# The scores and the down projection of a transformer layer in three f32r products instead of one fp32 product

**Profiler page.** How to read it: one execution, slowest core, us unless ns; L and a number is a source line. 1 busy time by engine, 2 the same in 40 slices (tenths; PEclk the granted TensorE clock), 3 DMA queues, 4 the chain that set the end, 5 groups by cost and what they waited for, 6 DMA issues and landing times.

```text
span 305.2 us, 6126 instructions
## 1 busy us (share of the span) xinstructions
PE 292.0 (96%) x2109; PEld 270.5 (89%) x2109; DVE 246.9 (81%) x459; ACT 206.3 (68%) x484; POOL 147.5 (48%) x115
## 2 busy tenths in 40 slices
PE   8579899999999999999999999999999999999896
PEld 2468788999998999999999999999999999999794
DVE  3899897959979587978979677987988767997945
ACT  3789968869446877568465886668464886848441
POOL 1697998393591536035391615234292534335030
PEclk9979999999999999999999999999999999999999
DMA  7993452023030010122030020132030001120231
GB/s 218 346 311 102 168 141 81 1 71 70 5 71 2 1 55 18 39 69 62 9 71 0 0 51 20 34 71 52 19 71 0 0 25 46 34 71 26 48 71 35
DMA packets 23247, 19.72 MB, mean 65 GB/s; under 512 B 3008, under 2 KB 21952, under 8 KB 23232
## 3 DMA queue, kind: packets, MB, share of 16 engines
q1 hardware_dynamic: 23232, 19.53, 24.1%
HBM read 18.22 MB, written 1.31 MB: 64 GB/s over the span
## 4 chain that ended last, share of the span: by engine, by line
PE 78%; DVE 13%; DMA 6%; issue 2%; ACT 1%; POOL 0%; SPq 0%; DVEq 0%
PE banks L1005 20%; PE banks L1007 19%; PE banks L1006 19%; PE banks L1170 8%; PE banks L1121 6%; PE banks L1084 4%; DMA inv_row<-inverse_rows 3%; DMA inverse_rows<-row_inv_t 2%; DVE rot L737 1%; DVE rot L738 1%; DVE qt L739 1%; DMA x_sb<-in_L_attn_x_dram 1%; DVE p L694 1%; DVE wv_lo L680 1%; DVE neg_max L757 1%
## 5 line engine op out<-in xcount | busy, mean ns | idle before, releaser
L374 POOL TENSOR_TENSOR qt<-qt,rot 128x512 f32<-128x512 f32 x32 | 41.0, 1287 | 57.6 <-DVE qt L739 57.6
L391 POOL TENSOR_TENSOR ot_lo<-heads_t,ot_hi 128x512 fp32r<-128x512 f32 x30 | 38.6, 1288 | 40.6 <-ACT ot_hi L512 40.6
L772 DVE TENSOR_TENSOR pt_lo<-banks,pt_hi 128x512 fp32r<-128x512 f32 x48 | 32.2, 681 | 17.6 <-ACT pt_hi L505 17.6
L482 ACT ACTIVATE p<-banks,neg_max 128x256 f32<-128x256 f32 x64 | 29.7, 490 | 18.6 <-DVE neg_max L757 18.6
L1005 PE MATMUL banks<-xt_hi,wq_hi 128*128 128x256 f32 x128 | 37.1, 290 | 3.1 <-POOL wq_lo L363 2.4
L1005 PE MATMUL banks<-wo_hi,ot_hi 128*128 128x256 f32 x128 | 37.6, 294 | 0.3 <-DVE ot_lo L806 0.3
L505 ACT CAST pt_hi<-banks 128x512 fp32r<-128x512 f32 x48 | 28.3, 597 | 12.1 <-PE banks L1121 11.8
L1007 PE MATMUL banks<-xt_hi,wq_lo 128*128 128x256 f32 x128 | 36.3, 283 | 0.0
L1006 PE MATMUL banks<-xt_lo,wq_hi 128*128 128x256 f32 x128 | 36.3, 283 | 0.0
L1007 PE MATMUL banks<-wo_hi,ot_lo 128*128 128x256 f32 x128 | 35.9, 281 | 0.0
L1006 PE MATMUL banks<-wo_lo,ot_hi 128*128 128x256 f32 x128 | 35.9, 281 | 0.0
(11 more groups left out here) (132 smaller groups left out, 934.9 us busy)
## 6 DMA issues: line engine op xcount, KB each, us to landing
inv_row<-inverse_rows SPq DMA_DIRECT2D x16, 512.0 KB, 5.0
x_sb<-in_L_attn_x_dram SPq DMA_DIRECT2D x4, 256.0 KB, 5.9
wd<-in_L_ffn_w_gate_dram SPq DMA_DIRECT2D x2, 512.0 KB, 6.0
inv_row<-in_L_attn_w_aq_dram SPq DMA_DIRECT2D x2, 512.0 KB, 8.4
wd<-in_L_ffn_w_down_dram SPq DMA_DIRECT2D x1, 1024.0 KB, 5.0
stage<-in_L_attn_w_ao_dram SPq DMA_DIRECT2D x2, 512.0 KB, 5.2
out_dram<-x_sb SPq DMA_DIRECT2D x3, 256.0 KB, 2.2
p<-in_L_attn_w_ak_dram SPq DMA_DIRECT2D x1, 512.0 KB, 4.3
```

Of the source, the lines that this page charges most:

```text
L374: pool.tensor_tensor(target, target, rot[:, i], ALU.add).then_inc(rope_done, 1)
L391: pool.tensor_tensor(ot_lo[:, t], heads_t[:, t], ot_hi[:, t].bitcast(F32), ALU.subtract).then_inc(o_ready, 1)
L482: e = act.activation(p1[:, h], s1[:, h // 2, h % 2 * T:(h % 2 + 1) * T], ACT.Exp, bias=neg_max[:, 1, h:h + 1], accum_out=row_sum[:, g % 2, ...
L772: dve.tensor_tensor(pt_lo[:, j], tp[(5 * g + j) % 2].rearrange("p (h q) -> p h q", h=H), pt_hi[:, j].bitcast(F32), ALU.subtract).then_inc( ...
```

**Starting point.**

| what | us |
|---|---|
| median of 3 runs | 306.96 (306.79 to 308.29) |
| profiled execution: its own time | 306.97 |
| profiled execution: span | 305.2 |
| TensorE matmuls busy, of the span | 292.0 (96%) |
| VectorE busy | 246.9 (81%) |
| ScalarE busy | 206.3 (68%) |
| GpSimd busy | 147.5 (48%) |
| busy between 45 and 135 us: TensorE, VectorE, ScalarE, GpSimd | 89.82, 74.20, 62.57, 46.04 |
| TensorE busy in the first 45 us | 36.24 |
| TensorE waits there for GpSimd's low parts of the weights `wq_lo`, `wu_lo` | 2.4 and 1.5 |

**Task.**

```python
xn = layernorm(x)
q = rope(einsum('bim,ghmd->bghid', xn, w_aq))
k = rope(einsum('bim,gmd->bgid', xn, w_ak))
v = einsum('bim,gmd->bgid', xn, w_av)
s = einsum('bghid,bgjd->bghij', q * D ** -0.25, k * D ** -0.25)
p = softmax(where(i < j, s - 1e30, s))
attn = einsum('bghid,ghdm->bim', einsum('bghij,bgjd->bghid', p, v), w_ao)
h = silu(xn @ w_gate) * (xn @ w_up)
h = keep_two_largest_of_four(h)
out = x + attn + h @ w_down
```

**Patch.** The scores of all groups but the first of batch 0, for both halves of the queries, and the down projection become three f32r products. For that ScalarE and GpSimd make high and low parts of all queries, of the kept hidden values, and in batch 0 of the down weights (there VectorE takes some of the low parts of weights). The high and low buffers lie over other buffers. The weights are loaded and split in smaller pieces straight into the places of their low parts, the first batch's projections issue the products that need only high parts first, the values of batch 0 are computed right after its keys, in the scores' banks, and the orders of calls on all engines are changed. The core of the diff:

```diff
-    UNSPLIT = G - 1
+    UNSPLIT = 1
...
+    HI_ON_SCALAR = [K1_W, V1_W, K0_W, V0_W, GATE00_W, Q01_W, Q00_W, GATE01_W, UP00_W, UP01_W, GATE11_W,
+                    GATE10_W, Q1_W, O0_W, D0_W, UP11_W, O2_W, UP10_W, Q2_W, Q3_W, O1_W, D1_W, O3_W]
+    LO_ON_VECTOR = [K1_W, V1_W, K0_W, Q00_W, Q01_W, Q1_W, D0_W, UP01_W, UP10_W, O1_W, Q3_W, D1_W, O2_W]
+    LO_ON_POOL = [V0_W, GATE00_W, UP00_W, GATE11_W, GATE01_W, GATE10_W, Q2_W, O0_W, UP11_W, O3_W]
...
-        wd = sb("wd", [P, A, R, M])
+        wd_hi, wd_lo = sb("wd_hi", [P, A, R, M], F32R), sb("wd_lo", [P, A, R, M], F32R)
...
-        kt_hi, kt_lo = sb("kt_hi", [P, G, T], F32R), sb("kt_lo", [P, G, T], F32R)
+        kt_hi, kt_lo = sb("kt_hi", [P, G, T], F32R), sb("kt_lo", [P, G, T], F32R, over="kt")
         qt = sb("qt", [P, H, T])
-        q1 = sb("q1", [P, 2, H, P], F32R)
-        q1_hi, q1_lo = q1[:, 0], q1[:, 1]
+        q_hi, q_lo = sb("q_hi", [P, H, T], F32R), sb("q_lo", [P, H, T], F32R, over="qt")
...
+        hid_hi, hid_lo = sb("hid_hi", [P, R, T], F32R, over="mag"), sb("hid_lo", [P, R, T], F32R, over="hid")
...
-            def queries_low(it, g):
-                wait_count(pool, query_hi_ready, it, G, g + 1 - UNSPLIT)
-                pool.tensor_tensor(q1_lo, qt[:, :, P:T], q1_hi.bitcast(F32), ALU.subtract).then_inc(query_ready, 1)
+            def q_low(it, g, tiles=range(TT)):
+                for t in tiles:
+                    rows = slice(t * P, (t + 1) * P)
+                    wait_count(pool, query_hi_ready, it, G * TT, (g - UNSPLIT) * TT + t + 1)
+                    pool.tensor_tensor(q_lo[:, :, rows], qt[:, :, rows], q_hi[:, :, rows].bitcast(F32), ALU.subtract
+                                       ).then_inc(query_ready, 1)
+
+            def hidden_low(it, a, tiles=range(TT)):
+                n = it * A + a
+                for t in tiles:
+                    pool.wait_ge(kept_hi_ready, n * TT + t + 1)
+                    rows = slice(t * P, (t + 1) * P)
+                    pool.tensor_tensor(hid_lo[:, :, rows], hid[:, :, rows], hid_hi[:, :, rows].bitcast(F32), ALU.subtract
+                                      ).then_inc(down_ready, 1)
...
             def batch(it):
+                heads_low(it - 1, 2, (0,))
                 rotary_sums(it, 0)
-                heads_low(it - 1, 2, (0,))
                 keys_low(it)
                 rotary_sums(it, 2)
                 heads_low(it - 1, 2, (1,))
-                queries_low(it, 0)
+                q_low(it, 0)
+                hidden_low(it - 1, 1)
+                heads_low(it - 1, 3, (0,))
                 rotary_sums(it, 4)
-                heads_low(it - 1, 3, (0,))
-                queries_low(it, 1)
+                q_low(it, 1)
                 heads_low(it - 1, 3, (1,))
                 rotary_sums(it, 6)
                 heads_low(it, 0, (0,))
-                queries_low(it, 2)
+                q_low(it, 2)
                 heads_low(it, 0, (1,))
+                hidden_low(it, 0)
                 rotary_sums(it, 8)
-                queries_low(it, 3)
-                heads_low(it, 1)
+                heads_low(it, 1, (0,))
+                q_low(it, 3)
+                heads_low(it, 1, (1,))
...
+            def hidden_high(it, a, tiles=range(TT)):
+                n = it * A + a
+                act.wait_ge(kept_ready, n + 1)
+                for t in tiles:
+                    rows = slice(t * P, (t + 1) * P)
+                    act.copy(hid_hi[:, :, rows], hid[:, :, rows]).then_inc(kept_hi_ready, 1)
...
-            def queries_high(it, g):
+            def q_high(it, g, tiles=range(TT)):
                 wait_count(act, rope_done, it, ROPE, 2 * (g + 2))
-                act.copy(q1_hi, qt[:, :, P:T]).then_inc(query_hi_ready, 1)
+                for t in tiles:
+                    rows = slice(t * P, (t + 1) * P)
+                    act.copy(q_hi[:, :, rows], qt[:, :, rows]).then_inc(query_hi_ready, 1)
...
+            def open_banks():
+                pe.wait_ge(warm_ready, 1)
+                pe.matmul(s0, warm[:, 0:P], warm[:], start=True, stop=True).then_inc(banks_open, 1)
...
-            def project(it, use, hi, lo):
+            def project(it, use, hi, lo, pieces_of):
 
                 for i in range(2):
                     bank_free(it, use + i)
+                    if isinstance(it, int):
+                        heads = [(c, h) for h in range(2) for c in range(KC)]
+                        piece_high(pe, pieces_of[i])
+                        for c, h in heads:
+                            pe.matmul(pj[i][:, h * T:(h + 1) * T], hi(c, 2 * i + h), xt_hi[:, c],
+                                      start=(c, h) == (0, 0), stop=False, skip_group_check=True)
+                        wait_count(pe, xt_ready, it, KC, KC)
+                        for c, h in heads:
+                            pe.matmul(pj[i][:, h * T:(h + 1) * T], hi(c, 2 * i + h), xt_lo[:, c],
+                                      start=False, stop=False, skip_group_check=True)
+                        piece_split(pe, pieces_of[i])
+                        for c, h in heads:
+                            last = pe.matmul(pj[i][:, h * T:(h + 1) * T], lo(c, 2 * i + h), xt_hi[:, c],
+                                             start=False, stop=(c, h) == (KC - 1, 1), skip_group_check=True)
+                        last.then_inc(pj_full, 1)
+                        continue
...
             def scores(it, g, tiles=(0, 1)):
-
+                unsplit = isinstance(it, int) and it == 0 and g == 0
                 if 0 in tiles:
-                    if isinstance(it, int) and it == 0 and g == 0:
-                        pe.wait_ge(const_ready, 1)
-                    wait_count(pe, rope_done, it, ROPE, 2 * (g + 1) + 1)
-                    laid = not isinstance(it, int) or it * G + g > 0
-                    if laid:
-                        wait_count(pe, mask_ready, it, G * TT, g * TT - 1)
+                    wait_count(pe, mask_ready, it, G * TT, g * TT + 1)
+                    if unsplit:
+                        wait_count(pe, rope_done, it, ROPE, 2 * (g + 1) + 1)
                     else:
-                        pe.matmul(s0.rearrange("p (h k) -> p h k", h=H), ident_b[:], over_heads(causal_b[:], H),
-                                  start=True, stop=False)
+                        wait_count(pe, key_ready, it, 2, g // 2 + 1)
+                        wait_count(pe, query_ready, it, G * TT, (g - UNSPLIT) * TT + 1)
                     for h in range(H):
-                        if h == 2:
-                            wait_count(pe, rope_done, it, ROPE, 2 * (g + 2))
-                        last = pe.matmul(s0[:, h * P:(h + 1) * P], qt[:, h, 0:P], kt[:, g, 0:P],
-                                         start=False, stop=(h == H - 1), skip_group_check=laid)
+                        heads = s0[:, h * P:(h + 1) * P]
+                        if unsplit:
+                            if h == 2:
+                                wait_count(pe, rope_done, it, ROPE, 2 * (g + 2))
+                            last = pe.matmul(heads, qt[:, h, 0:P], kt[:, g, 0:P], start=False, stop=(h == H - 1),
+                                             skip_group_check=True)
+                        else:
+                            last = product(heads, q_hi[:, h, 0:P], q_lo[:, h, 0:P], kt_hi[:, g, 0:P],
+                                           kt_lo[:, g, 0:P], False, h == H - 1, shared=True)
                     last.then_inc(s_full, 1)
                 if 1 in tiles:
-                    laid = not isinstance(it, int) or it * G + g > 0
-                    if laid:
-                        wait_count(pe, mask_ready, it, G * TT, g * TT)
-                    split = not isinstance(it, int) or it * G + g >= UNSPLIT
-                    if split:
-                        wait_count(pe, key_ready, it, 2, 2)
-                        wait_count(pe, query_ready, it, G, g + 1 - UNSPLIT)
+                    wait_count(pe, mask_ready, it, G * TT, g * TT + 2)
+                    if not unsplit:
+                        wait_count(pe, key_ready, it, 2, g // 2 + 1)
+                        wait_count(pe, query_ready, it, G * TT, (g - UNSPLIT) * TT + 2)
                     for i in range(2):
-                        diagonal = s1[:, i].rearrange("p (h k) -> p h k", k=T)[:, :, P:T]
-                        if not laid:
-                            pe.matmul(diagonal, ident_b[:], over_heads(causal_b[:], 2), start=True, stop=False,
-                                      skip_group_check=True)
                         for h in range(2):
                             heads = s1[:, i, h * T:(h + 1) * T]
-                            if split:
-                                last = product(heads, q1_hi[:, 2 * i + h], q1_lo[:, 2 * i + h], kt_hi[:, g], kt_lo[:, g],
-                                               False, h == 1, shared=True)
-                            else:
+                            if unsplit:
```

(123 more changed lines are left out.)

491 lines of the change are left out of this document (262 added, 229 removed).

**Estimate beforehand.** The prediction took TensorE to bound the kernel: 306.96 - 4.7 (down projection) - 0.5 (second score tiles) - 2.5 (start) + 1.0 (new waits) gives about 300.3 us. It said 299.8 us, range 294.5 to 305.

**After the run.** Change in run time: +4.8%.

| | before | after |
|---|---|---|
| time, median of 4 runs side by side (range) | 306.88 us (306.77 to 308.29) | 322.08 us (321.75 to 322.45) |
| ratio, 95% interval | | 1.0485 (1.0452 to 1.0518) |
| span of the profiled execution | 305.2 us | 320.6 us |

The forecast was 299.8 us, in a range from 294.5 to 305. The kernel became slower by 15.2 us.

What follows compares the result with a forecast made beforehand.

Steps and rivals of the forecast that it cites:

- TensorE bounds the middle of the run: Between 45 and 135 us TensorE is busy 89.82 of 90 us, so work taken from it there shortens the run.
- The down projection gives 4.7 us: Down projection: 64 groups of three f32r products at 0.36 us replace fp32 matmuls at 0.43 each, saving about 4.7 us.
- First score tiles, between 2.6 us won and 4.5 lost, taken as zero: First score tiles, 15 groups: twelve f32r products of 128 columns take 0.72 to 1.19 us against 0.89 for four fp32 matmuls.
- New waits, 1 us: First score tiles and down products now wait for a cast and a GpSimd subtraction, priced at 1 us.
- GpSimd fits at 65%: About 43 us of new low parts on GpSimd raise it from 48% to some 65%, which fits on average.
- The start gives 2.5 us: First 45 us, TensorE idle almost 9: values right behind keys, smaller pieces and high parts first win back about 2.5 us.
- the 0.5 us for the second score tiles of batch 0: Second score tiles of two groups of batch 0: 8 matmuls get the same f32r exchange, saving about 0.5 us.
- A way to the slower side through 128-column products: First score tiles: if f32r products of 128 columns run no faster than fp32, 27 us more, about 327 us; slower 0.11.

**Why the prediction was wrong.**

**The main cause.** The kernel became slower, 322.08 us after 306.88, and most of that comes from the first score tiles (128 queries against 128 keys) in f32r. With these alone put back to four fp32 matmuls, the rest of the change kept, it took 312.45 us: they cost 9.6 of the 15.2 us. With the third of their three products left out, and its low part still made and waited for, it took 317.0 us. The stretches of the profiled executions (us, cut where each batch begins) show where:

| | before | after | third product left out | first tiles in fp32 |
|---|---|---|---|---|
| batch 0 | 71.57 | 79.65 | 76.52 | 76.55 |
| batch 1 | 70.25 | 72.98 | 71.95 | 70.92 |
| batch 2 | 69.86 | 72.48 | 71.14 | 69.89 |
| batch 3 and the rest | 93.52 | 95.49 | 95.69 | 93.64 |

Taken in this order, the 9.6 us have two parts.

- *The third product, about 5 us.* An f32r product follows the last one by 0.11 us at 64, at 128 and at 192 columns alike, and by 0.12 at 256. Twelve took 1.38 us where the four fp32 matmuls took 0.89. The same number of products in the kernel before, on operands that lay ready, lengthened its span by 4.1 us, about 1 us a stretch, which is their price without any wait for high and low parts. In the changed kernel the middle batches gave back 1.0 and 1.3 us without the third product, and batch 0 3.1 us; there the lower level of TensorE's clock also ended at 40 us instead of 44.4, so that this is in part the clock. The rule of the Trainium skill ("TensorE: Matmul & The Clock Gate", section "LDWEIGHTS (loading the stationary operand)") that loading the stationary operand takes about its columns over 1.2, in ns, gives an estimate of 107 ns for its 128 columns at any width of the moving operand. The measured 0.11 us agrees with it at the upper clock level; at the lower one (granted clock 0.50 from 37.0 to 42.3 us) the products were 0.21 us apart at 128 and at 256 columns, twice the rule's figure, and the measurement decides. No run here varied the stationary operand, so what sets the floor isn't shown.
- *The high and low parts, about 4.5 us.* That is what is left from 317.0 to 312.45 us, with equal time on TensorE (290.1 and 289.7 us busy). By the table it lies behind batch 0. With the third product left out TensorE waited there for low parts made on GpSimd, 1.5 us for those of the queries and 1.2 us for those of the hidden values; with the first tiles in fp32 neither wait shows. GpSimd's work in the second batch went from 30.9 to 43.2 us after the change, and in the chain that ended last its share went from 0 to 29%, TensorE's from 78 to 19%. These waits are 2.7 us of this part; the rest of it wasn't isolated.

Point by point:

- *TensorE bounds the middle of the run, and whatever is taken from it shortens the run as long as the others deliver in time.* This failed, and it bore the whole sum. TensorE was busy for 89.82 of 90 us, but a chain through VectorE was as long, though VectorE was busy for only 74.20. With three of four down projection matmuls left out, TensorE had 14.8 us less work and the two middle batches lasted 70.44 and 69.86 us, as before (70.25 and 69.86). TensorE waited 14.8 us instead, for the two banks of the projections, which VectorE empties when it rotates the queries. A full engine didn't show that taking from it would pay.
- *The down projection gives 4.7 us.* Nearly half of that was already a wrong price: 0.43 us per fp32 matmul was read from a group of four at the end of the run; in the loop eight take 3.27 us (0.41 each) against 2.94 for the 24 products, 2.6 us in all 64. The rest fell to the point above: the down projection's products alone, on ready operands, made the kernel 308.36 us after 306.73, not faster.
- *First score tiles, between 2.6 us won and 4.5 lost, taken as zero.* The row that was nearest, transposes of the same 128 columns at 0.10 us each, gave the slow end, and the products came in beyond it: 0.49 us more for each of 15 groups, 7.3 us by their starts on TensorE, of which the span showed 4.1 us when the operands lay ready. Even the middle of the range was a loss of about 1 us, and the only row of that width stood at its slow end.
- *New waits, 1 us; GpSimd fits at 65%.* It was busy for 57%, so it did fit. But an average didn't price latency: a score tile now stands behind a rotation, a cast on ScalarE and a subtraction of 1.39 us on GpSimd, and TensorE's idle time in the second batch went from 0.07 to 1.92 us.
- *The start gives 2.5 us.* At 30 us TensorE had been busy for 26.26 us instead of 22.52, as forecast in kind. In the next 15 us it was busy for 9.87 instead of 13.72. It waited 3.1 us until VectorE had multiplied a hidden tile out of the bank that the transposed probabilities needed, and 2.0 us for a low part of the probabilities on VectorE, and after a stretch with 1.17 of 6.30 us busy the granted clock was 0.51, the lower level of 1.2 GHz, from 34 to 44 us. The sum had the gain and not the new order's waits.
- *The sum and the slower side.* The terms give 300.3 us; the 0.5 us from there to 299.8 had no reason, and the 0.5 us for the second score tiles of batch 0 wasn't measured alone. A way to the slower side through 128-column products was named, at 0.22 us each and 327 us. The products took half of that; at 0.11 us they already lose, and the rest came from the waits. That 322.08 us lies near 327 is chance.

**What stays open.** With the first score tiles in fp32 the kernel is still 5.6 us above 306.88, nearly all in the first batch, whose end comes 5.0 us later. Mending the order of VectorE's work there and keeping TensorE busy brought the second batch forward by 1.6 us and the time down by 1.05; cutting five splits of weights on VectorE brought it forward by 1.1 and the time down by 0.5; in the changed kernel, filling TensorE's gap, with the clock held at 2.4 GHz, brought it forward by 1.9 and the time down by 0.6. These times were taken in different sets of runs, in which the kernel before moved by up to 0.7 us, so only the first may be more than noise. The three may overlap, and the rest, some 3.4 us of the first batch, wasn't separated.

**What to carry to other kernels.**

An engine that is busy all the time may share the limit with a chain on another engine, here through the two banks that one fills and the other empties: before a saving on it is counted, look for what would release its next instruction, or leave work out and see whether the period moves. Three f32r products replace an fp32 matmul at a gain only where the columns are many; here 256 gained little and 128 lost, since each product has a floor. A split into high and low parts in front of a matmul is priced by its place in the order, cast and subtraction one after the other, and not by the share of the engine that does it.

**What the runs showed of the hardware that was not expected.**

The floor per f32r product: 0.11 us at 64, 128 and 192 columns at the upper clock level, and 0.21 us at 128 and at 256 columns at the lower one. For a stream of weight loads and matmuls of 128 columns, the Trainium skill ("TensorE: Matmul & The Clock Gate", section "Back-to-back issue gap") states about 81 ns each; the f32r products here took 110, and the measurement decides.

An operation of VectorE can wait for one of GpSimd. The same comparison twice in the changed kernel, first with GpSimd idle, then begun while GpSimd subtracts (start, us):

```profile
155.82 0.69 DVE L874 TENSOR_TENSOR beats<-mag 128x512 bf16<-128x512 f32 x1
...
201.83 1.66 POOL L394 TENSOR_TENSOR q_lo<-qt,q_hi 128x512 fp32r<-128x512 f32 x1 [0.37 <-ACT q_hi L574]
...
202.26 1.77 DVE L874 TENSOR_TENSOR beats<-mag 128x512 bf16<-128x512 f32 x1
```

It took 1.77 instead of 0.69 us and ended 0.54 us after the subtraction. In the changed kernel four of the eight such comparisons took about 1.77 us, in the kernel before one. In the second batch this comparison and two other operations of the same step took 2.6 us more than before, of the 3.2 us by which VectorE's work there grew. The Trainium skill ("SBUF — State Buffer", section "🔬 SBUF: two separate sides") says that an operation of VectorE with two inputs in SBUF and one of GpSimd that reads SBUF lock each other out, the first to start keeping the shared ports to its end; these numbers agree with it. These waits don't explain the longer loop: with the first score tiles in fp32 VectorE still took 61.03 us in the second batch, and that batch was nearly back at its length of before.
